# A fused mixer and feed-forward kernel: softplus steps between the first slot's conv taps, and a reordering around the last tile and the down sweeps

## The chip, the cores and the metric

The kernel runs on one core of one Trainium2 chip. A core has five engines that run side by side, each with a queue of its own in program order: TensorE (PE: matrix products), VectorE (DVE), ScalarE (ACT), GpSimd (POOL) and SyncE (SP, which here only issues DMA transfers). They meet through semaphores: an instruction waits until a counter has reached a value. The metric is the device time of one execution in microseconds.

## The reference

The input x has 2048 tokens of 512 features in fp32. Two blocks follow each other, each with a residual sum and a layer norm behind it:

```python
h = rmsnorm(x, ln1_w)
h = x + mamba2(h)                  # in-projection, conv of 4 taps + silu, dt = softplus(dt + dt_bias),
                                   # chunks of 128 tokens: decays exp(cumsum(dt*A)), att = (C B^T)*decay,
                                   # y = att @ (X*dt) + C @ state + D*X, gated by silu(z); out-projection
h2 = rmsnorm(h, ln2_w)
a = h + (silu(h2 @ gate.T) * (h2 @ up.T)) @ down.T     # MLP, 1792 wide
x = layernorm(x + a)
f = (silu(x @ W_gate.T) * (x @ W_up.T)) @ W_down.T     # FFN, 1376 wide
x = layernorm(x + f)
```

The state of the mixer runs from one chunk of 128 tokens to the next, 16 chunks in all.

## The kernel before, in words

Each fp32 operand of a large product is split into a high and a low part, and each product is made as three: high times high, low times high, high times low (L628 to L630 in the projections, L830 in the feed-forward units, L902 to L904 in the down steps). ACT mostly makes the high parts by a copy, DVE or POOL the low parts by a subtract.

**Mixer.** Eight tiles of 256 tokens, each of two slots of one chunk. In a slot PE makes the decays (L693 and L694, from at_hi and at_lo) and the scores (L700), then projects a part of the next tile (L628 to L630), then the out-projection of the chunk before and the outputs of this chunk (L717 to L726), and in the second slot it transposes the normalised tile after next (L639), which ACT and DVE split into hT_hi (L960) and hT_lo (L1321). Beside it DVE works off its own list: in slot 0 the state (L1401), the skip sum (L1411), the weighing of the scores (L1433), three steps that start the softplus of the next tile (L1329 to L1333), y_low (L1419), 12 conv taps (L1381), the residual sum h1b (L1426); in slot 1 the other 17 softplus steps on 128x8 tiles (L1345 to L1372), then weighing, y_low, six taps, the norm of the tile after next (L1314) and h1b. Each softplus step needs the one before it. ACT evacuates the projection, makes the silus of the conv (L955), loads the exp table (L1021) and makes at_hi (L1014, which needs the last softplus steps); POOL makes ldt (L1900), gate_y (L1881), cdec (L1906), xw (L1914), at_lo (L1862) and mdt (L1869). During the last three tiles the first four blocks of 256 tokens are made ready for the feed-forward part (xf L1503, transposed by PE at L822, split and summed by L1512 to L1527, L1805 and L1812).

**Feed-forward.** Four phases of 1024 tokens: two of MLP with 14 units each, two of FFN with 11. A unit is seven products of six matmuls (42 at L830); its weights come as slot_raw, whose low part slot_lo POOL makes in four pieces (L1787, low_of_weights). DVE forms the sums of a product u (L1608 to L1614) and the gated products (L1620 to L1630). The activations go out to memory (store_act) and come back as araw, of which ACT makes a_hi (L1153) and DVE a_lo (L1534). Behind the units of a phase come two sweeps of F down steps (12 matmuls each, L902 to L904), with the weights dn_raw split into dn_hi (L1123) and dn_lo; in the first sweep the next phase's tokens are made ready too, as four pairs at given steps (xf L1503, transposed at L822). POOL doubles the residual (L1887), and DVE adds it to the result (L1546).

What sets the order is the code: each engine's list is written out by hand, and SP issues all DMAs in one order, so that a wait in front of one holds back those behind it.

## Time and profile before

| | |
|---|---|
| time, median of 3 runs | 1112.0 us (1111.53 to 1112.2) |
| the profiled execution's own time | 1113.76 us |
| its span | 1112.0 us |
| PE busy | 1037.7 us (93%) |
| DVE, POOL, ACT busy | 744.8, 658.4, 483.0 us |

By place: the mixer starts up until 57 us, runs steady tiles of 34 us until 227, and its last tiles, in which the feed-forward part is made ready, until 308.7. The units of the four phases lie at 308.7 to 456.8, 542 to 677, 761 to 867 and 933 to 1039, each followed by its down sweeps; the last matmul ends at 1100.4. Times within the trace count from the span's start. An idle time in brackets stands ahead of the instruction that it delayed, with the instruction that ended it.

### The profile page before, as it was taken

The page shows a single profiled execution, that of the slowest core. Times are in us where ns is not written, and L with a number is a line of the kernel's source. Part 1 is how long each engine was busy: PE and PEld are TensorE (multiplying, and loading weights), DVE is VectorE, ACT ScalarE, POOL GpSimd, SP SyncE. Part 2 cuts the span into 40 slices and gives each one's busy share as a digit, 9 for nine tenths or more (in the row PEclk, how much of TensorE's full clock was granted, in tenths as well). Part 3 has the DMA queues.
Part 4 walks back from the last instruction along what each step waited for, and adds up shares of the span by engine and source line. Part 5 has one row for each costly group of instructions (what it writes and reads, how often), then busy time and mean ns, then how long its engine had stood idle before and what let it go on. Part 6 is the DMA issues. An engine that isn't in the chain of part 4 may idle for free. (4 is left out here: it accounts for less than half of the span.)

```text
span 1112.0 us, 15494 instructions
## 1 busy us (share of the span) xinstructions
PE 1037.7 (93%) x5074; PEld 855.2 (77%) x5074; DVE 744.8 (67%) x1398; ACT 483.0 (43%) x849; POOL 658.4 (59%) x619
## 2 busy tenths in 40 slices
PE   5799999988798999999999999999999999999995
PEld 4677777866577888778788887887888788888884
DVE  6788888899864555686356556764566786566645
ACT  5467676675633333542233345432333532334420
POOL 6443533526669776663877766638777536876500
PEclk9899999999899999999999999999999999999998
DMA  5110111212312333844333349453334834334733
GB/s 190 39 39 25 54 57 38 77 39 76 95 58 95 114 114 121 293 154 151 134 114 114 114 151 312 153 175 136 107 105 150 301 115 142 114 114 139 259 97 121
DMA packets 68038, 138.83 MB, mean 125 GB/s; under 512 B 7680, under 2 KB 14080, under 8 KB 67840
## 3 DMA queue, kind: packets, MB, share of 16 engines
q1 hardware_dynamic: 67968, 137.95, 36.9%
q8 instruction: 37, 0.61, 0.2%
q14 instruction: 33, 0.27, 0.1%
HBM read 99.12 MB, written 38.80 MB: 124 GB/s over the span
## 5 line engine op out<-in xcount | busy, mean ns | idle before, releaser
L1787 POOL TENSOR_TENSOR slot_lo<-slot_raw,slot_hi 128x448 fp32r<-128x448 f32 x200 | 228.1, 1172 | 120.2 <-ACT slot_hi L1111 120.2
L830 PE MATMUL bank<-hf_hi,slot_hi 128*128 128x512 f32 x700 | 274.1, 392 | 6.2 <-DVE u L1611 3.4
L830 PE MATMUL bank<-hf_hi,slot_lo 128*128 128x512 f32 x700 | 272.5, 389 | 0.0
L830 PE MATMUL bank<-hf_lo,slot_hi 128*128 128x512 f32 x700 | 272.4, 389 | 0.0
L902 PE MATMUL bank<-dn_hi,a_hi 128*128 128x512 f32 x400 | 158.2, 395 | 4.3 <-DVE a_lo L1534 4.3
L830 PEld LDWEIGHTS bank<-hf_hi,slot_hi 128*128 128x128 f32 x700 | 131.4, 188 | 36.1 <-DVE u L1611 5.3
L904 PE MATMUL bank<-dn_hi,a_lo 128*128 128x512 f32 x400 | 157.1, 393 | 0.0
L1534 DVE TENSOR_TENSOR a_lo<-araw,a_hi 128x512 fp32r<-128x512 f32 x100 | 102.3, 1032 | 81.5 <-ACT a_hi L1153 81.4
L903 PE MATMUL bank<-dn_lo,a_hi 128*128 128x512 f32 x400 | 156.8, 392 | 0.0
L830 PEld LDWEIGHTS bank<-hf_hi,slot_lo 128*128 128x128 f32 x700 | 131.4, 188 | 27.6
L830 PEld LDWEIGHTS bank<-hf_lo,slot_hi 128*128 128x128 f32 x700 | 131.4, 188 | 27.3 <-issue 0.5
L1153 ACT ACTIVATE a_hi<-araw 128x512 fp32r<-128x512 f32 x100 | 62.1, 630 | 129.6 <-PE bank L904 123.5
L628 PE MATMUL bank<-hT_hi,win_hi 128*128 128x256 f32 (+1 forms) x352 | 105.0, 298 | 14.3 <-ACT zs L947 7.6
L629 PE MATMUL bank<-hT_lo,win_hi 128*128 128x256 f32 (+1 forms) x352 | 100.6, 286 | 0.0
L630 PE MATMUL bank<-hT_hi,win_lo 128*128 128x256 f32 (+1 forms) x352 | 100.5, 286 | 0.0
L1180 ACT ACTIVATE sg<-bank 128x512 f32<-128x512 f32 x50 | 29.9, 599 | 158.3 <-PE bank L830 158.3
L1184 ACT ACTIVATE bank<-bank 128x512 f32<-128x512 f32 x50 | 29.1, 582 | 151.9 <-DVE bank L1626 151.9
L1111 ACT ACTIVATE slot_hi<-slot_raw 128x1792 fp32r<-128x1792 f32 x50 | 84.7, 1695 | 17.9 <-POOL slot_raw L1771 17.9
L902 PEld LDWEIGHTS bank<-dn_hi,a_hi 128*128 128x128 f32 x400 | 75.8, 189 | 20.8 <-DVE a_lo L1534 5.4
L904 PEld LDWEIGHTS bank<-dn_hi,a_lo 128*128 128x128 f32 x400 | 75.7, 189 | 16.0
L1608 DVE TENSOR_TENSOR u<-bank,u 128x512 f32<-128x512 f32 x50 | 34.6, 692 | 79.7 <-ACT u L1172 78.4
L903 PEld LDWEIGHTS bank<-dn_lo,a_hi 128*128 128x128 f32 x400 | 75.9, 190 | 15.5
(160 smaller groups left out, 1925.2 us busy)
## 6 DMA issues: line engine op xcount, KB each, us to landing
act_scratch<-prod SPq DMA_DIRECT2D x50, 512.0 KB, 2.9
araw<-act_scratch SPq DMA_DIRECT2D x100, 256.0 KB, 3.1
slot_raw<-in_w_gu SPq DMA_DIRECT2D x50, 384.0 KB, 3.8
dn_raw<-in_w_dn SPq DMA_DIRECT2D x50, 256.0 KB, 4.9
a<-in_w_gu SPq DMA_DIRECT2D x50, 128.0 KB, 3.1
xin<-in_x SPq DMA_DIRECT2D x16, 256.0 KB, 2.7
xres<-in_x SPq DMA_DIRECT2D x16, 256.0 KB, 2.6
h_scratch<-h1b SPq DMA_DIRECT2D x16, 256.0 KB, 2.8
```

What stands on the lines that cost most here:

```text
L628: nc.tensor.matmul(psum, ah, bh, start=start and i == 0, stop=False)
L629: nc.tensor.matmul(psum, ah, bl, start=False, stop=False)
L630: mm = nc.tensor.matmul(psum, al, bh, start=False, stop=stop and i == n - 1)
L830: mm = nc.tensor.matmul(psum[:], w[slot][:, wb, k, :], h[:, xb, k, :], start=start and k == 0 and i == 0, stop=k == 1 and i == 2, skip_gro ...
L902: nc.tensor.matmul(psum[:], a_hi[a][:, tok], dn_hi[p][:], start=f == 0, stop=False)
L903: nc.tensor.matmul(psum[:], a_hi[a][:, tok], dn_lo[p][:], start=False, stop=False)
L904: mm = nc.tensor.matmul(psum[:], a_lo[a][:, tok], dn_hi[p][:], start=False, stop=f == F - 1)
L1111: nc.scalar.activation(slot_hi[slot][:], slot_raw[slot][:].rearrange("p b (k m) -> p b k m", k=2), ACT.Copy).then_inc(wt_hi, 1)
L1153: nc.scalar.activation(a_hi[m % STEP_BUFS][:], araw[m % RAW_BUFS][:], ACT.Copy).then_inc(ahi_ready, 1)
L1534: V.tensor_tensor(a_lo[m % STEP_BUFS][:], araw[m % RAW_BUFS][:], a_hi[m % STEP_BUFS][:].bitcast(F32), ALU.subtract).then_inc(alo_ready, 1)
L1608: V.tensor_tensor(u2[i][:], b2[:], u2[i][:], ALU.add).then_inc(u2_ready, 1)
L1787: G.tensor_tensor(lo[:, part], w[:, part], hi[:, part].bitcast(F32), ALU.subtract).then_inc(wt_lo, 1)
```

## The change

It touches seven places.

1. The 17 later softplus steps move from the second slot into the first, between its conv taps: one behind each of the first six taps, two behind each of the other six. In tile 5 a step of a norm root comes with each of the last six pairs. In the second slot the steps of the norm root of the tile after next now stand between the taps, two at a time.
2. ACT makes at_hi of the next tile's first chunk ahead of the last two conv silus, not behind them.
3. Last tile: DVE updates the state ahead of the skip sum, POOL's gate_y moves behind ldt and at_lo, and two of the four pieces of slot_lo of units 1 and 2 go from POOL to DVE, behind L1626 of the unit before; PE waits for both.
4. SP issues araw of steps 4 and 5 in the last unit of a phase, the first two pairs of phase 1 earlier, the residual loads one per step, and the stores and loads of the second sweep in two parts.
5. ACT makes the third a_hi of a phase in its last unit, ahead of the dn_hi copies, which move to the first down step.
6. POOL's slot_lo of the second unit of the next phase moves behind the doubling of the residual.
7. DVE normalises the first pair of phase 1 in phase 0's last unit but one, and the second pair of each phase one step earlier.

```diff
-                    if ph == 0 and f == F - 3:
+                    if f == F - 1:
+                        for n in range(2):
+                            load_act(ph, 0, RAW_BUFS + n)
                     store_act(g)
...
+                    if ph == 0 and f == F - 4:
                         after_mixer()
...
-                    if f == F - 2 and ph < NPH - 1:
+                    if f == (F - 2 if ph else F - 4) and ph < NPH - 1:
                         load_pair(ph + 1, 0)
                         load_pair(ph + 1, 1)
...
-                        if s == 0 and f == 4:
-                            for c in range(CPF):
-                                load_res(ph, 0, c)
-                        if n + RAW_BUFS < 2 * F:
+                        if s == 0 and 4 <= f < 4 + CPF:
+                            load_res(ph, 0, f - 4)
+                        if 2 <= n < 2 * F - RAW_BUFS:
                             load_act(ph, (n + RAW_BUFS) // F, (n + RAW_BUFS) % F)
...
-                        if s == 1 and f == 9:
-                            for c in range(CPF):
+                        if s == 1 and 8 <= f < 10:
+                            for c in (2 * (f - 8), 2 * (f - 8) + 1):
                                 store_y(ph, 0, c)
...
-                pe.wait_ge(wt_lo, 4 * (g + 1))
+                pe.wait_ge(wt_lo, 4 * (g + 1) - 2 * min(g, 2))
+                if ph == 0 and 1 <= u <= 2:
+                    pe.wait_ge(shared_lo, 2 * u)
...
                 def late():
                     if here == NT1 - 2:
                         high_of_pair(0, 2)
-                        decay_inputs(i.next(), 0, 1 - parity(i))
+                    decay_inputs(i.next(), 0, 1 - parity(i))
...
                 if u == F - 1:
-                    for n in range(2):
+                    for n in range(3):
                         high_of_act(ph, n)
...
                 F, n = FS[ph], s * FS[ph] + f
-                if n + 2 < 2 * F:
+                if 0 < n < 2 * F - 2:
                     high_of_act(ph, n + 2)
+                if s == 0 and f == 0:
+                    highs_of_down(ph, 3)
...
+                    def small_steps():
+                        soft.step()
+                        soft.step()
+                        if root is not None:
+                            root.step()
+
+                    conv_pair(i.next(), 0, soft.step)
+                    if here == NT1 - 2:
+                        normalize_pair(0, 1)
+                    conv_pair(i.next(), 2, small_steps)
+                    soft.rest()
...
-                    softplus_rest(i.next(), root.step if ahead else lambda: None)
                     weigh(i, c)
...
-                        if normed(ph + 1) and f == pair_steps(ph)[j] - 2:
+                        if normed(ph + 1) and j and f == pair_steps(ph)[j] - 2 - (j == 1):
                             normalize_pair(ph + 1, j)
...
+            def low_of_weights(g):
...
+                dve.wait_ge(wt_hi, g + 1)
+                n = BLOCKS * BW // 4
+                for k in range(2, 4):
+                    part = slice(k * n, (k + 1) * n)
+                    V.tensor_tensor(lo[:, part], w[:, part], hi[:, part].bitcast(F32),
+                                    ALU.subtract).then_inc(shared_lo, 1)
...
             def end_of_mixer(u, k):
 
+                if u < 2 and k == 1:
+                    low_of_weights(u + 1)
...
+                        if ph == 0 and f == F - 2 and k == 0:
+                            normalize_pair(1, 0)
...
-                for k in range(4):
+                for k in range(2 if 1 <= g <= 2 else 4):
...
+                if s == 1 and f == F - 2:
+                    low_of_weights(U0[ph] + F + 1)
...
-            gate_y(end.next(-1), CPT - 1, 1 - b)
             weigh_dt(end, 0)
             low_decay(end, 1, b)
+            gate_y(end.next(-1), CPT - 1, 1 - b)
```

Line numbers in what follows are those of each kernel's own file. On DVE, in the first slot of tile 6, the end of the 12 taps (acc) and the residual sum h1b stood so before:

```order
L1381 SCALAR_TENSOR_TENSOR acc_137<-u,par,acc_137 128x256
L1381 SCALAR_TENSOR_TENSOR acc_138<-u,par,acc_138 128x256
L1426 TENSOR_TENSOR h1b_189<-bank,xres_187 128x512
L1512 TENSOR_TENSOR x_196<-x_196,bank 128x256
L1514 TENSOR_TENSOR x_196<-x_196 128x256
```

and stand so in the changed kernel:

```order
L1374 SCALAR_TENSOR_TENSOR dt_w<-dt_p,dt_s 128x8
L1378 SCALAR_TENSOR_TENSOR dts_164<-dt_w,dt_m 128x8
L1402 SCALAR_TENSOR_TENSOR acc_137<-u,par,acc_137 128x256
L1381 TENSOR_TENSOR das<-dts_164,neg_a 128x8
L1385 CAST das_hi_167<-das 128x8
L1402 SCALAR_TENSOR_TENSOR acc_138<-u,par,acc_138 128x256
L1387 TENSOR_TENSOR das_lo_169<-das,das_hi_167 128x8
L1447 TENSOR_TENSOR h1b_189<-bank,xres_187 128x512
```

The last five of the 17 softplus steps (L1374 to L1387, before L1359 to L1372) have come between the last taps, and h1b, which PE's L700 waits for at this place, follows the last of them.

On ACT, at the end of the second slot of a steady tile, the conv silus (xbc), at_hi of the next tile and the hT_hi copies stood so before:

```order
L947 ACTIVATE zs_154<-bank 128x256 x2
L955 ACTIVATE xbc_153<-acc_139,par 128x256
L955 ACTIVATE xbc_153<-acc_140,par 128x256
L1014 ACTIVATE at_hi<-tri,das_hi_167 128x128 x4
L1021 ACT_TABLE_LOAD
L1021 ACTIVATE warm<-one 128x1
L960 ACTIVATE hT_hi<-bank 128x4x128 x2
```

and now:

```order
L952 ACTIVATE zs_154<-bank 128x256 x2
L1019 ACTIVATE at_hi<-tri,das_hi_167 128x128 x4
L960 ACTIVATE xbc_153<-acc_139,par 128x256
L960 ACTIVATE xbc_153<-acc_140,par 128x256
L1026 ACT_TABLE_LOAD
L1026 ACTIVATE warm<-one 128x1
L965 ACTIVATE hT_hi<-bank 128x4x128 x2
```

The four at_hi copies stand in front of the last two silus; the table load and hT_hi follow the silus at once.

On ACT, in the last unit and the first down steps of phase 1, the copies a_hi, dn_hi and the activations of the unit (sg, bank) stood so before:

```order
L1172 ACTIVATE u_1_198<-bank 128x512
L1153 ACTIVATE a_hi_218<-araw_209 128x512
L1153 ACTIVATE a_hi_219<-araw_210 128x512
L1180 ACTIVATE sg_202<-bank 128x512
L1184 ACTIVATE bank<-bank 128x512
L1123 ACTIVATE dn_hi<-dn_raw 128x512 x3
L1153 ACTIVATE a_hi_217<-araw_211 128x512
L1153 ACTIVATE a_hi_218<-araw_212 128x512
```

and now:

```order
L1176 ACTIVATE u_1_198<-bank 128x512
L1157 ACTIVATE a_hi_218<-araw_209 128x512
L1157 ACTIVATE a_hi_219<-araw_210 128x512
L1157 ACTIVATE a_hi_217<-araw_211 128x512
L1184 ACTIVATE sg_202<-bank 128x512
L1188 ACTIVATE bank<-bank 128x512
L1127 ACTIVATE dn_hi<-dn_raw 128x512 x3
L1157 ACTIVATE a_hi_218<-araw_212 128x512
```

The third a_hi (from araw_211) has moved from behind three dn_hi copies to a place ahead of the unit's sg.

## Rows read from the trace of the kernel before

**Rows 1.** Page part 1, whole span: busy us, share, instructions.

```profile
PE 1037.7 (93%) x5074; PEld 855.2 (77%) x5074; DVE 744.8 (67%) x1398; ACT 483.0 (43%) x849; POOL 658.4 (59%) x619
```

**Rows 2.** Windows view, two stages: length, busy per engine, PEclk, DMA share.

```profile
227.00:308.70 81.70, 64.55 (x366) 51.30 (x365) 72.09 (x151) 51.91 (x111) 47.65 (x39) 0.92 0.22 71
...
933.00:1039.00 106.00, 106.00 (x468) 87.53 (x467) 66.97 (x104) 38.59 (x51) 81.27 (x86) 1.00 0.42 143
```

**Rows 3.** Windows view of two stretches at a lower granted clock.

```profile
286.60:293.40 6.80, 6.11 (x18) 4.75 (x17) 4.38 (x8) 5.24 (x10) 2.52 (x4) 0.50 0.50 154
...
685.90:689.30 3.40, 3.40 (x10) 2.63 (x9) 1.75 (x2) 1.49 (x3) 2.45 (x3) 0.50 1.02 336
```

**Rows 4.** PE's waits, 57 to 240: waiter, releaser, us in total, times, longest.

```profile
PE bank L693 <- ACT at_hi L1014: 9.9, 6, 1.9
PE bank L628 <- DVE hT_lo L1321: 0.9, 3, 0.3
```

**Rows 5.** Timeline, ACT, 175 to 210: start, us, instruction, [idle before, releaser].

```profile
175.40 1.26 ACT L1014 ACTIVATE at_hi<-tri,das_hi 128x128 fp32r<-128x128 f32 x4
...
207.93 0.91 ACT L955 ACTIVATE xbc<-acc,par 128x256 f32<-128x256 f32 x2 [2.25 <-DVE acc L1381]
```

**Rows 6.** Timeline, DVE and POOL, 191 to 198.

```profile
191.20 2.07 DVE L1381 SCALAR_TENSOR_TENSOR acc<-u,par,acc 128x256 f32<-128x256 f32 x5 [0.42 <-ACT acc L944]
...
196.82 0.17 DVE L1353 TENSOR_SCALAR dt_p<-dt_z 128x8 f32<-128x8 f32 x1
...
197.03 1.28 DVE L1356 SCALAR_TENSOR_TENSOR dt_p<-dt_p,dt_z 128x8 f32<-128x8 f32 x1
...
197.00 1.29 POOL L1900 TENSOR_TENSOR ldt<-ldt,mdt 128x512 f32<-128x512 f32 x1 [8.87 <-ACT ldt L1038]
```

**Rows 7.** PE's waits, 240 to 345.

```profile
PE bank L822 <- DVE xf L1503: 4.4, 3, 2.9
PE bank L693 <- POOL at_lo L1862: 4.1, 1, 4.1
...
PE bank L830 <- POOL slot_lo L1787: 2.9, 1, 2.9
PE bank L700 <- DVE h1b L1426: 1.2, 1, 1.2
```

**Rows 8.** Timeline, DVE, 274 to 285: first and last of 17 softplus steps.

```profile
274.93 0.87 DVE L1345 TENSOR_SCALAR dt_w<-dt_e 128x8 f32<-128x8 f32 x1
...
284.25 0.17 DVE L1372 TENSOR_TENSOR das_lo<-das,das_hi 128x8 fp32r<-128x8 f32 x1
```

**Rows 9.** Timeline, POOL and DVE, 335 to 338.

```profile
335.07 4.43 POOL L1787 TENSOR_TENSOR slot_lo<-slot_raw,slot_hi 128x448 fp32r<-128x448 f32 x4
...
336.76 0.69 DVE L1626 TENSOR_TENSOR bank<-bank,u 128x512 f32<-128x512 f32 x1
```

**Rows 10.** PE's waits of five stretches: 440:500, 540:560, 670:700, 860:885, 1040:1050.

```profile
PE bank L822 <- DVE xf L1503: 4.0, 4, 1.4
...
PE bank L830 <- DVE u L1611: 1.7, 1, 1.7
...
PE bank L902 <- DVE a_lo L1534: 1.8, 1, 1.8
...
PE bank L902 <- DVE a_lo L1534: 2.1, 1, 2.1
...
PE bank L902 <- DVE a_lo L1534: 0.4, 1, 0.4
```

**Rows 11.** Timeline, POOL and DVE, 538 to 545.

```profile
538.45 4.48 POOL L1787 TENSOR_TENSOR slot_lo<-slot_raw,slot_hi 128x448 fp32r<-128x448 f32 x4 [1.81 <-ACT slot_hi L1111]
...
544.28 0.69 DVE L1546 TENSOR_TENSOR res<-bank,res 128x512 f32<-128x512 f32 x1 [9.06 <-POOL res L1887]
```

**Rows 12.** Timeline, ACT, 681 to 685.

```profile
681.49 1.88 ACT L1123 ACTIVATE dn_hi<-dn_raw 128x512 fp32r<-128x512 f32 x3 [2.23 <-DMA dn_raw<-in_w_dn]
683.27 1.13 ACT L1153 ACTIVATE a_hi<-araw 128x512 fp32r<-128x512 f32 x2
```

More of the change, by code:

```diff
@@ L375, in build @@
         h1_squared, h1_step = sem("h1_squared"), sem("h1_step")
+        shared_lo = sem("shared_lo")
         sums_ready, wt_hi, wt_lo, down_hi, down_lo = (sem("sums_ready"), sem("wt_hi"), sem("wt_lo"), sem("down_hi"),
@@ L1071, in mixer_slot @@
                     decay_inputs(i, c + 1, parity(i))
-                elif here != NT1 - 2:
-                    decay_inputs(i.next(), 0, 1 - parity(i))
                 load_exp_table(i.of(CPT, c + 1))
@@ L1186, in unit, with highs_of_down @@
                     high_of_weights(g + 2)
-                if u >= F - 3:
-                    for f in range(F):
-                        if units_before(ph, f) == u - (F - 4):
-                            high_of_down(ph, f)
+                if F - 3 <= u < F - 1:
+                    highs_of_down(ph, u - (F - 4))
+            def highs_of_down(ph, freed):
+                for f in range(FS[ph]):
+                    if units_before(ph, f) == freed:
+                        high_of_down(ph, f)
             def end_of_mixer(u, k):
@@ L1448, in mixer_slot @@
                         y_low(prev, pc)
[L1449 to L1452 removed]
+                    soft = Softplus(i.next())
+                    root = h1_root(0) if here == NT1 - 3 else None
+                    def small_steps():
[4 more added lines that the diff above has]
+                    conv_pair(i.next(), 0, soft.step)
+                    if here == NT1 - 2:
+                        normalize_pair(0, 1)
+                    conv_pair(i.next(), 2, small_steps)
+                    soft.rest()
+                    if root is not None:
                         root.rest()
                         normalize_pair(0, 0)
[L1455 to L1461 removed]
                     if not start:
@@ L1472, in mixer_slot, with root_steps @@
                     y_low(prev, pc)
-                    conv_pair(i.next(), PART0)
+                    def root_steps():
+                        root.step()
+                        root.step()
+                    conv_pair(i.next(), PART0, root_steps if ahead else lambda: None)
                     if ahead:
@@ L1666, in _ @@
             root = norm_root(Tile(1))
-            softplus_rest(Tile(0), root.step)
+            Softplus(Tile(0)).rest(root.step)
             conv_pair(Tile(0), 2)
@@ L1685, in _ @@
             normalize_pair(0, 3)
+            update_state(end.next(-1), CPT - 1)
             add_skip(end.next(-1), CPT - 1, 1 - pb)
-            update_state(end.next(-1), CPT - 1)
             low_of_sums(0, 2)
@@ L1846, in down_step @@
                         low_of_sums(ph + 1, j)
-                for v in range(2):
-                    if s == 1 and f == 1:
-                        sums_of_weights(U0[ph] + F + v)
-                        low_of_weights(U0[ph] + F + v)
+                if s == 1 and f == 1:
+                    sums_of_weights(U0[ph] + F)
+                    low_of_weights(U0[ph] + F)
+                    sums_of_weights(U0[ph] + F + 1)
+                if s == 1 and f == F - 2:
+                    low_of_weights(U0[ph] + F + 1)
             def over_queries(v):
```

93 lines of the change are left out of this document (48 added, 45 removed).

## Prediction

> **What bounds the kernel now.** I read the page's engine line first, then the windows view by stage, then PE's waits of each stage, then the timeline around each wait. PE is busy 1037.7 of 1112.0 us [rows 1]: the reader is to see that all other engines together can give back at most the 74.3 us in which PE stands still. The change takes no matmul away, so each gain must come out of those idle times or out of stretches in which PE works at the lower clock. The windows view shows the weakest stage: from 227 to 308.7, PE is busy 64.55 of 81.70 us, at a mean granted clock of 0.92 [rows 2]. Elsewhere the waits are small and named: 9.9 us in six waits for at_hi and 0.9 in three for hT_lo in the steady tiles [rows 4], and some 10 us around the down sweeps [rows 10].
>
> **Steady tiles: +1.4 us.** The four at_hi copies took 1.26 us at the tile's end, ahead of hT_hi [rows 5]. Now they stand ahead of the last two silus, where ACT was idle for 2.25 us waiting for a tap [rows 5]. They need das_lo, which is now done a slot earlier. So hT_hi and hT_lo come over 1 us earlier and the 0.9 us of waits on hT_lo [rows 4] go; the cover is that idle time, and without it the silus would be up to 1.26 us later. The six at_hi waits stand in front of each second chunk: ACT makes at_hi there behind silus that wait for the taps of the first slot, and these taps now carry softplus steps. A tap takes 2.07 / 5 = 0.41 us and a free step 0.17 [rows 6], and a step beside a tap adds less, as the tap does not depend on it; but each wait there may grow by some tenths. Against that POOL's mdt and at_lo no longer fall late in the slot. I take +0.5 for both together, and -2 to +2 as bounds. Sum 0.9 + 0.5 = 1.4, from -1 to +3.
>
> **Tiles 5 to 7, 227 to 308.7: +6.8 us.** Before, the 17 steps of tile 6's second slot run from 274.93 to 284.25 + 0.17 = 284.42, 9.5 us [rows 8], against 17 x 0.17 = 2.9 us if each took what a free one does [rows 6]. Behind them stand the weighing and xf, and PE waits for xf three times, 4.4 us in all, the longest 2.9 [rows 7]. With the steps gone from there, xf is ready some 7 us earlier, before PE asks. I count 3.6 of the 4.4 us, the longest and the one right behind it. PE then also ran at half its clock from 286.6 to 293.4 [rows 3], after it had waited those 3.6 us. PE was busy for 6.11 us there; half of that, 3.0 us, comes back if it doesn't wait. On the other side, the steps are now in the first slot in front of h1b: eleven of them, up to 11 x 0.17 = 1.9 us, stand between the last six taps and delay h1b by what the taps do not cover, 1.5 us as I estimate, and L700 waits for h1b already, 1.2 us [rows 7]. The norm of the pair and the state follow behind, so not all of it is lost: I take -0.6 for the first slot. At the last tile PE waits 4.1 us for at_lo [rows 7], which POOL makes behind gate_y and ldt. With gate_y behind them the wait shortens, by 4.1 us at most, but PE needs at_hi as well, and the rest of the queues in front of unit 0 stays; I take +0.8. Sum 3.6 + 3.0 - 0.6 + 0.8 = 6.8, from 0 (all of it is eaten by later waits before unit 0) to 9.
>
> **Pieces of slot_lo on DVE: -1.6 us.** Unit 2 waits 2.9 us for POOL's slot_lo [rows 7]: four pieces in 4.43 us, 1.1 each [rows 9]. Now POOL makes two, and DVE two behind L1626, which starts as the unit's last product ends and takes 0.69 [rows 9]. DVE queues L1630 and the next unit's u behind them. The trace has no such subtract on DVE that stands free; L1626 has the same number of columns within a tenth and takes 0.69. So PE waits 0.1 + 0.6 + 2 x 0.6 = 1.9 us at unit 2, where it waited 2.9, but also at unit 1, where it did not wait. With POOL at work beside it, a piece may last as long as a POOL operation: 1.28 against 0.17 us is what a DVE step took that began beside ldt [rows 6]. I take 2.3 for unit 1 and 2.2 for unit 2: 2.9 - 4.5 = -1.6, from -4 (each DVE piece waits for a POOL piece) to 0.
> The Trainium skill speaks against this edit too: "Perfetto Trace Analysis", section "Optimizing Scalar/DVE Operations", says that VectorE and GpSimd share an SBUF read port, so that moving work between them might not help. By it the two halves would come one after the other and unit 1 would lose all that unit 2 gains, which is about the -4 end. The 1.28 us step agrees with it in kind; no row shows it for slot_lo.
>
> **Feed-forward: +12.3 us**, six places of one kind, where a chain got going late.
> - Phase 0's down sweep waits four times for xf, 4.0 us, the longest 1.4 [rows 10]. The first two pairs are now normalised earlier, the first within the units; their loads come two units earlier. I count 1.4 + 1.0 = +2.4; bounds 1 and 4.
> - The first units of phases 1 and 2: at 548 PE waits 1.7 us for u [rows 10], and as long at 767. DVE's u stands behind the last residual sums, which waited 9.06 us for POOL's doubling [rows 11], and that stood behind 4.48 us of slot_lo [rows 11]. With slot_lo behind the doubling, DVE is done 4 us earlier, and the wait goes: 2 x 1.7 = +3.4. slot_lo then ends later by the doubling, but it is for the second unit, 42 matmuls behind the first: a matmul takes 106.00 / 468 = 0.2265 us at full speed [rows 2], so 9.5 us. Bounds 1.7 and 3.4.
> - Step 2 of the down sweeps of phases 1 and 2 waits 1.8 and 2.1 us for a_lo [rows 10]: ACT makes its a_hi at 683.27 behind dn_hi copies that waited 2.23 us for their DMA [rows 12]. Now a_hi is made in the unit before. Each wait was followed by a stretch at half the clock; at 685.9 it lasted 3.4 us, with 10 matmuls where 0.2265 us each would make 15 [rows 3]. That is 5 x 0.2265 = 1.1 us by the count, 1.7 by halving. I take 1.4 for phase 1 and 0.8 for phase 2: 1.8 + 1.4 + 2.1 + 0.8 = +6.1, from 3.5 to 7.2.
> - Phase 3's 0.4 [rows 10] likewise: +0.4.
> 2.4 + 3.4 + 6.1 + 0.4 = 12.3, from 7 to 15. SP's edits I cost at nothing else: what hides them is that araw is needed four steps (4 x 12 matmuls, 10.9 us) after its load is issued. If that cover goes, a late araw costs PE a wait per step.
>
> **Sum.** 1.4 + 6.8 - 1.6 + 12.3 = 18.9. From the profiled execution's own time, 1113.76 - 18.9 = 1094.9 us; that execution lies 1.8 above the median of the runs, 1112.0, so the forecast for a median is 1093.
>
> **Rivals.**
> *R1, the mixer gives nothing.* Late h1b in each first slot eats what the second slots gain, and PE falls to the lower clock at another place. For it: L700 and xf wait in a row there already [rows 7]. Against it: 9.5 us of steps leave the slot with the longest waits. 18.9 - 1.4 - 6.8 = 10.7: 1113.8 - 10.7 - 1.8 = 1101.
> *R2, slower: the small steps meet POOL.* A step that begins beside a POOL operation took 1.28 us, not 0.17 [rows 6]. In the first slot POOL makes at_lo and mdt and others while the taps run. If four of the 17 steps are caught in each tile, that is 4 x 1.1 = 4.4 us, less some 0.7 that, as I estimate, h1b has to spare, 3.7 in each of seven tiles, 26 us: 1112 - 18.9 + 26 = 1119. It decides from 18.9 / 7 + 0.7 = 3.4 us per tile, three steps caught. For it: the 9.5 us of rows 8. Against it: POOL was idle 8.87 us before ldt [rows 6], a stretch in which most first-slot taps fall.
> The Trainium skill states the mechanism in "SBUF — State Buffer", section "Who interferes with whom": a VectorE instruction with two SBUF inputs contends with a GpSimd one that reads SBUF, and one of them fully blocks. The trace agrees, 1.28 against 0.17 us; the taps have two SBUF inputs as well, so that the page does not make the steps worse off than their neighbours.
> *R3, SP's new order holds transfers back.* araw of steps 4 and 5 wait for a free buffer in front of store_act, and the transfers are dense there: at 685.9 the DMA share is 1.02 [rows 3], and dn_raw was late by 2.23 us [rows 12]. If half of the feed-forward's gain goes, 18.9 - 6.1 = 12.8: 1113.8 - 12.8 - 1.8 = 1099.
>
> **How the numbers follow.** The forecast has 62 in 100, R1 18, R3 8, R2 9, and 3 for all of it cancelling. The forecast's own range is 1087 to 1099, from the bounds of its terms, which will not all fall one way. The range for 8 in 10 is 1086 to 1104: it takes in R1 and R3 and leaves out R2. Faster by over 0.2%, about what can be told from no change here (2.2 us): 62 + 18 + 8 = 88; within 0.2%: 3; slower: 9.
>
> **What would show it.** Right: no PE wait for xf of over 1 us between 280 and 290, and a granted clock of full speed there; no waits at 548 and 767 nor for a_lo at step 2; units 1 and 2 each waiting some 2 us for shared slot_lo. Wrong: waits of L700 for h1b above 3 us in every tile, softplus steps of over 1 us between taps, at_hi waits longer than 1.9, or new waits for araw or dn_hi in the down sweeps.

## The result and the profile after

The changed kernel takes 1107.81 us (median of 8 runs, 1106.46 to 1110.03), the kernel before, run beside it, 1112.43 (1111.13 to 1114.06): a ratio of 0.9955, 95% interval 0.9945 to 0.9965. It is faster by some 5 us; 19 were forecast, and 1107.81 lies above the range of 1086 to 1104. The profiled execution took 1107.01 us, against 1113.76 before, so that pair of traces shows 6.8 us, somewhat more than the medians.

The engine line on the page of the changed kernel, to be read beside [rows 1]:

```profile
PE 1039.5 (94%) x5074; PEld 856.1 (77%) x5074; DVE 721.7 (65%) x1402; ACT 483.1 (44%) x849; POOL 657.9 (60%) x615
```

PE does the same work (1039.5 against 1037.7 us busy), so the idle time went from 74.3 to 65.8 us. PE's list of 5074 matmuls is the same in both kernels, in the same order. So each matmul of the one trace has its counterpart in the other, and the difference of their starts, read at the borders of the stages, tells what each stage gained or lost. Borders are times of the trace before; negative is faster:

| stage (us in the trace before) | forecast | in the trace |
|---|---|---|
| start, to 62 | 0 | +0.2 |
| steady tiles, 62 to 229 | -1.4 | -2.8 |
| tiles 5 to 7, 229 to 308.7 | -6.8 | -1.5 |
| units 0 to 2, 308.7 to 345 | +1.6 | +3.9 |
| other units of phase 0, to 456 | 0 | +0.4 |
| phase 0's pairs, 456 to 490 | -2.4 | -2.3 |
| first units of phase 1, 490 to 552 | -1.7 | -2.0 |
| phase 1 with its step 2, 552 to 765 | -3.2 | -3.1 |
| first units of phase 2, 765 to 772 | -1.7 | -2.0 |
| phase 2 with its step 2, 772 to 905 | -2.9 | +1.5 |
| 905 to 960 | 0 | +1.3 |
| phase 3, from 960 | -0.4 | -0.7 |
| sum | -18.9 | -7.0 |

(The sum is taken before rounding.) Three stages hold nearly the whole miss: tiles 5 to 7 (5.3 us), units 0 to 2 (2.3) and phase 2 (4.4), 12.0 against 11.9 us; the small rows beside them nearly cancel. PE's waits (waiter, releaser, us in total, times, longest) show what stands there now. In the steady tiles and tile 5, 57 to 240, to be read beside [rows 4]:

```profile
PE bank L696 <- ACT at_hi L1019: 10.7, 6, 2.4
PE bank L703 <- DVE h1b L1447: 2.0, 1, 2.0
```

The waits for hT_lo are gone, those for at_hi have grown from 9.9 to 10.7 us, and a wait of 2.0 us for h1b is new. From 240 to 345, beside [rows 7]:

```profile
PE bank L833 <- issue: 4.9, 2, 3.0
PE bank L703 <- DVE h1b L1447: 2.9, 1, 2.9
PE bank L696 <- ACT at_hi L1019: 2.5, 1, 2.5
PE bank L825 <- DVE xf L1532: 2.0, 2, 1.5
```

Of xf's 4.4 us 2.0 are left and of at_lo's 4.1 a wait of 2.5 for at_hi; but h1b costs 2.9, not 1.2, and there are two waits in front of a unit (L833), not one. Phase 0's pairs (440 to 500) and phase 2's first steps (860 to 885), beside [rows 10]:

```profile
PE bank L907 <- DVE a_lo L1563: 1.1, 1, 1.1
PE bank L825 <- DVE xf L1532: 1.0, 1, 1.0
```

```profile
PE bank L907 <- DVE a_lo L1563: 2.6, 1, 2.6
```

The waits for u at 548 and 767 and those at step 2 no longer appear; a wait of 2.6 us in phase 2 is new, at step 3. Four stretches at half the clock follow such waits (start and end, length, busy us and instructions of PE, PEld, DVE, ACT, POOL, then the granted clock), as [rows 3] show two of before:

```profile
228.70:235.50 6.80, 5.88 (x21) 4.84 (x22) 3.70 (x12) 1.34 (x3) 5.16 (x5) 0.50 0.24 77
273.10:279.90 6.80, 6.10 (x22) 4.74 (x23) 5.89 (x16) 3.26 (x6) 2.79 (x4) 0.50 0.22 78
320.90:324.30 3.40, 3.40 (x9) 2.64 (x8) 0.18 (x1) 1.03 (x2) 0.00 (x0) 0.50 0.69 223
873.80:877.20 3.40, 3.40 (x8) 2.72 (x9) 2.81 (x1) 1.32 (x4) 2.92 (x1) 0.50 0.51 154
```

The one that [rows 3] show at 286.6 is gone, and so is that at 685.9. But one stands now at 228.7, where there was none before, one at 273.1 that is twice as long as that of before at the same place (272.9 to 276.3), one in unit 1, and one behind the new wait in phase 2. A fifth, 300.4 to 303.8, stood before too, at 303.6.

**Tile 5.** The timeline of DVE in the kernel before, the first of the 12 taps and h1b (start, us, engine, line, operation, tiles, count, [idle before, releaser]):

```profile
222.02 0.47 DVE L1381 SCALAR_TENSOR_TENSOR acc<-u,par,acc 128x256 f32<-128x256 f32 x1
...
229.14 0.69 DVE L1426 TENSOR_TENSOR h1b<-bank,xres 128x512 f32<-128x512 f32 x1
```

and of DVE and PE in the changed kernel:

```profile
219.46 0.47 DVE L1402 SCALAR_TENSOR_TENSOR acc<-u,par,acc 128x256 f32<-128x256 f32 x1
...
227.56 1.41 DVE L1532 SCALAR_TENSOR_TENSOR xf<-xf,h_rstd,ln_row 128x512 f32<-128x512 f32 x2
228.89 0.68 DVE L1447 TENSOR_TENSOR h1b<-bank,xres 128x512 f32<-128x512 f32 x1
...
229.62 2.07 PE L703 MATMUL bank<-xbc 128*128 128x512 f32 x2 [2.01 <-DVE h1b L1447]
```

From the first tap to the start of h1b it takes 9.4 us, where it took 7.1 before: the 17 softplus steps add 2.3 us, as the last taps, with three small steps behind each, start 0.75 us apart, where a tap alone takes 0.41 [rows 6]. Behind the taps come the rest of the norm root and xf, and only then h1b, for which L703 waits. Before, h1b ended at 229.83 and L700 started at 230.05 without a wait. Now PE comes to this place 2.6 us earlier, by what the steady tiles gained, and h1b ends only 0.3 us earlier. PE then works through 6.8 us at half its clock.

**Tile 6.** The same view of the kernel before, 260 to 271:

```profile
260.52 5.06 DVE L1381 SCALAR_TENSOR_TENSOR acc<-u,par,acc 128x256 f32<-128x256 f32 x5
...
267.70 2.45 DVE L1381 SCALAR_TENSOR_TENSOR acc<-u,par,acc 128x256 f32<-128x256 f32 x6
270.07 0.68 DVE L1426 TENSOR_TENSOR h1b<-bank,xres 128x512 f32<-128x512 f32 x1
```

and of the changed kernel, 260 to 274:

```profile
260.91 1.26 DVE L1402 SCALAR_TENSOR_TENSOR acc<-u,par,acc 128x256 f32<-128x256 f32 x1
262.09 1.00 DVE L1358 TENSOR_SCALAR dt_w<-dt_e 128x8 f32<-128x8 f32 x1
...
268.71 0.47 DVE L1402 SCALAR_TENSOR_TENSOR acc<-u,par,acc 128x256 f32<-128x256 f32 x1
...
273.07 0.68 DVE L1447 TENSOR_TENSOR h1b<-bank,xres 128x512 f32<-128x512 f32 x1
...
260.40 1.49 POOL L1909 TENSOR_TENSOR at_lo<-tri,das_lo 128x512 fp32r<-128x512 f32 x1
...
273.80 2.07 PE L703 MATMUL bank<-xbc 128*128 128x512 f32 x2 [2.90 <-DVE h1b L1447]
```

The taps begin at 260.91, beside POOL's at_lo: the first takes 1.26 us, and the first softplus step behind it 1.00, not 0.17. But before the change the taps stood beside the same work of POOL, and five of them took 5.06 us. From the first tap to the start of h1b it takes 12.2 us, 9.6 before. Of these 2.6 us the first six taps, with six steps among them and xf behind, account for 0.6 (7.8 us against 7.2), and the last six taps with their eleven steps for 2.0 (268.71 to 273.07, 4.4 us against 2.4); there POOL is idle until 272.22. PE waits 2.90 us for h1b, where it waited 1.2 [rows 7].

### The profile page after: what moved, and what is told of

Its sections match the earlier page's. It is cut to its first block, busy times and chain, and to the rows that moved or that the text cites. A ratio compares the mean times of both kernels' runs of the same rounds, so it can differ in the third digit from the quotient of the medians.

```text
span 1105.3 us, 15494 instructions
## 1 busy us (share of the span) xinstructions
PE 1039.5 (94%) x5074; PEld 856.1 (77%) x5074; DVE 721.7 (65%) x1402; ACT 483.1 (44%) x849; POOL 657.9 (60%) x615
## 4 chain that ended last, share of the span: by engine, by line
PE 48%; DVE 4%; POOL 2%; DMA 2%; ACT 1%; issue 1%; SPq 0%; DVEq 0%; ACTq 0%
PE bank L833 29%; PE bank L907 6%; PE bank L908 6%; PE bank L909 6%; DVE a_lo L1563 1%; DMA dn_raw<-in_w_dn 1%; POOL slot_lo L1832 1%; POOL hf_lo L1857 1%; DMA out<-res 1%; DVE xf L1532 0%; DMA slot_raw<-in_w_gu 0%; PE bank L825 0%; DVE x L1543 0%; ACT hf_hi L1146 0%; DVE res L1627 0%
## 5 line engine op out<-in xcount | busy, mean ns | idle before, releaser
L1832 POOL TENSOR_TENSOR slot_lo<-slot_raw,slot_hi 128x448 fp32r<-128x448 f32 x196 | 223.8, 1174 | 110.8 <-ACT slot_hi L1115 110.7
L833 PE MATMUL bank<-hf_hi,slot_hi 128*128 128x512 f32 x700 | 275.1, 393 | 5.3 <-issue 4.9
L833 PE MATMUL bank<-hf_hi,slot_lo 128*128 128x512 f32 x700 | 273.2, 390 | 0.0
L833 PE MATMUL bank<-hf_lo,slot_hi 128*128 128x512 f32 x700 | 273.2, 390 | 0.0
L833 PEld LDWEIGHTS bank<-hf_hi,slot_hi 128*128 128x128 f32 x700 | 131.8, 188 | 36.5 <-issue 6.2
L1563 DVE TENSOR_TENSOR a_lo<-araw,a_hi 128x512 fp32r<-128x512 f32 x100 | 106.9, 1080 | 79.7 <-ACT a_hi L1157 79.6
L833 PEld LDWEIGHTS bank<-hf_hi,slot_lo 128*128 128x128 f32 x700 | 131.8, 188 | 27.8
L833 PEld LDWEIGHTS bank<-hf_lo,slot_hi 128*128 128x128 f32 x700 | 131.7, 188 | 27.4 <-issue 0.5
L631 PE MATMUL bank<-hT_hi,win_hi 128*128 128x256 f32 (+1 forms) x352 | 108.0, 307 | 10.5 <-ACT zs L952 4.8
L1947 POOL TENSOR_TENSOR ldt<-ldt,mdt 128x512 f32<-128x512 f32 x16 | 21.1, 1319 | 117.5 <-ACT ldt L1043 117.5
L1838 POOL TENSOR_TENSOR dn_lo<-dn_raw,dn_hi 128x512 fp32r<-128x512 f32 x50 | 70.7, 1442 | 28.7 <-ACT dn_hi L1127 28.7
```

Of the source, the lines that this page charges most:

```text
L631: nc.tensor.matmul(psum, ah, bh, start=start and i == 0, stop=False)
L833: mm = nc.tensor.matmul(psum[:], w[slot][:, wb, k, :], h[:, xb, k, :], start=start and k == 0 and i == 0, stop=k == 1 and i == 2, skip_gro ...
L1563: V.tensor_tensor(a_lo[m % STEP_BUFS][:], araw[m % RAW_BUFS][:], a_hi[m % STEP_BUFS][:].bitcast(F32), ALU.subtract).then_inc(alo_ready, 1)
L1832: G.tensor_tensor(lo[:, part], w[:, part], hi[:, part].bitcast(F32), ALU.subtract).then_inc(wt_lo, 1)
L1838: G.tensor_tensor(dn_lo[p][:], dn_raw[p][:], dn_hi[p][:].bitcast(F32), ALU.subtract).then_inc(down_lo, 1)
```

## The experiments

Times are medians of the runs; because chips differ by up to 2.3 us, the ratio to the kernel before on the same chip decides (the changed kernel: 0.9955). The stages come from the traces as above, one trace for each kernel; at places that an edit does not touch they differ too, by up to 2.4 us in the start (to 62), so that a stage is read as an edit's effect only where the edit works.

**The split of slot_lo undone.** The timeline of the changed kernel first, of DVE, POOL and PE in units 0 to 2:

```profile
319.33 1.15 DVE L1735 TENSOR_TENSOR slot_lo<-slot_raw,slot_hi 128x448 fp32r<-128x448 f32 x2
...
337.13 2.19 DVE L1735 TENSOR_TENSOR slot_lo<-slot_raw,slot_hi 128x448 fp32r<-128x448 f32 x2
...
334.85 2.24 POOL L1832 TENSOR_TENSOR slot_lo<-slot_raw,slot_hi 128x448 fp32r<-128x448 f32 x2
...
337.74 1.10 POOL L1812 TENSOR_TENSOR slot_raw<-slot_raw,a 128x256 f32<-128x256 f32 x1
...
320.58 0.52 PE L833 MATMUL bank<-hf_hi,slot_hi 128*128 128x512 f32 x1 [1.94 <-issue]
...
339.42 0.47 PE L833 MATMUL bank<-hf_hi,slot_hi 128*128 128x512 f32 x1 [2.98 <-issue]
```

```diff
-                pe.wait_ge(wt_lo, 4 * (g + 1) - 2 * min(g, 2))
-                if ph == 0 and 1 <= u <= 2:
-                    pe.wait_ge(shared_lo, 2 * u)
+                pe.wait_ge(wt_lo, 4 * (g + 1))
...
-                if u < 2 and k == 1:
-                    low_of_weights(u + 1)
...
-                for k in range(2 if 1 <= g <= 2 else 4):
+                for k in range(4):
```

> The changed kernel with one edit undone: POOL again makes all four pieces of slot_lo of units 1 and 2. Theory: the split put a wait of 1.9 us in front of unit 1, and a half-clock stretch of 3.4 us behind it (320.9 to 324.3); the two together moved PE back by 3.8 us there, and unit 2's wait of 2.98 us stayed as long as before. Without the split unit 1 starts without a wait, unit 2 waits about 2.9 us again, and the time falls by 3.5 to 4.2 us against the changed kernel's 1107.8, to about 1104. Rival: the clock falls at this place in any case, since PE has just left a stretch of waits; then only the 1.9 us come back, and the time is about 1106.

It took 1104.97 us, a ratio of 0.9925 (0.9904 to 0.9945). In its trace the stage from 308.7 to 345 is as long as before, to 0.01 us, so all 3.9 us came back. The windows view of the stretch that was at half the clock, and PE's waits from 300 to 345:

```profile
320.90:324.30 3.40, 3.40 (x17) 2.82 (x16) 1.55 (x3) 2.20 (x3) 2.27 (x4) 1.00 0.32 123
...
PE bank L833 <- POOL slot_lo L1828: 2.9, 1, 2.9
```

The stretch runs at full clock here, with 17 matmuls where there were 9, so the rival falls; no other trace without the split has a half-clock stretch in unit 1 either. The split lost in unit 1 and won nothing in unit 2. In unit 1 DVE's two pieces were fast (1.15 us), but they begin behind L1655, at the very end of the unit before, so PE waited 1.94 us where it had not waited at all. In unit 2 they met POOL's sums and took 2.19 us, and PE waited 2.98, as long as before, though POOL had done its own half by 337.09. The profile names no releaser for these two waits ("issue"), but each ends 0.1 us behind DVE's pieces, at 320.48 and 339.32.

**The early araw undone.** First the changed kernel, ACT, DVE and PE at step 3 of phase 2:

```profile
869.12 0.63 ACT L1127 ACTIVATE dn_hi<-dn_raw 128x512 fp32r<-128x512 f32 x1 [3.75 <-DMA dn_raw<-in_w_dn]
...
870.61 0.63 ACT L1157 ACTIVATE a_hi<-araw 128x512 fp32r<-128x512 f32 x1
...
870.75 0.42 DVE L1541 TENSOR_TENSOR x<-x,bank 128x256 f32<-128x256 f32 x1 [4.67 <-ACT x L1138]
...
873.78 0.79 PE L907 MATMUL bank<-dn_hi,a_hi 128*128 128x512 f32 x1 [2.65 <-DVE a_lo L1563]
```

and the row for dn_raw in the view of DMAs (KB each, us from issue to landing), of the changed kernel, 860 to 874, and of the kernel before, 869 to 883, which is the same place of the program:

```profile
dn_raw<-in_w_dn SPq DMA_DIRECT2D x1, 256.0 KB, 8.0
...
dn_raw<-in_w_dn SPq DMA_DIRECT2D x1, 256.0 KB, 5.3
```

The load of the last dn_raw takes 8.0 us, not 5.3; ACT waits 3.75 us for it, with the pair's hf_hi and x and a_hi queued behind, and DVE's a_lo then stands behind the sums of the pair.

```diff
-                    if f == F - 1:
-                        for n in range(2):
-                            load_act(ph, 0, RAW_BUFS + n)
                     store_act(g)
...
-                        if 2 <= n < 2 * F - RAW_BUFS:
+                        if n + RAW_BUFS < 2 * F:
```

> The changed kernel with one edit undone: araw of steps 4 and 5 is loaded in the first two down steps again, not in the last unit. Theory: these two loads, 256 KB each, go out ahead of the last unit's store and of the fifth group of dn_raw, and in phase 2 this dn_raw lands 2.7 us later than before against the unit's end; ACT's dn_hi holds back the a_hi behind it, and PE waits 2.65 us and then works at half its clock. Without the edit this dn_raw lands earlier, PE's wait at 871 is under 0.7 us, phase 2's down sweep keeps its 3.8 us of gain, and the time falls by 4 to 5 us, to about 1103. Rival: the araw loads that come later cost as much in steps 4 and 5, as they did before the change; then PE waits there for araw by a_lo, and the time stays within 1 us of 1107.8.

It took 1111.25 us, a ratio of 0.9985 (0.9971 to 0.9998): slower than the changed kernel by 3 us. In phase 2 the theory held in part: the last dn_raw lands after 6.1 us, not 8.0, and the wait of 2.65 us is gone. But the rival was right about the rest. ACT's timeline in phase 0, and PE's waits from 462 to 492 and from 860 to 885:

```profile
468.64 0.63 ACT L1154 ACTIVATE a_hi<-araw 128x512 fp32r<-128x512 f32 x1 [2.90 <-DMA araw<-act_scratch]
...
PE bank L904 <- DVE a_lo L1560: 2.6, 1, 2.6
...
PE bank L904 <- DVE a_lo L1560: 0.3, 1, 0.3
```

ACT waits 2.90 us for araw, and PE 2.6 us for a_lo behind it. From 456 to 490 the trace is 3.2 us slower than the changed kernel's, in phase 1 1.5 us, and in phase 2 it gains 2.1, not 4 to 5. So the early loads pay; what costs is ACT's order behind them (below).

**h1b first.**

```diff
-                    conv_pair(i.next(), 2, small_steps)
-                    soft.rest()
+                    if here == NT1 - 2:
+                        conv_pair(i.next(), 2)
+                    else:
+                        conv_pair(i.next(), 2, small_steps)
+                        soft.rest()
+                    if not start:
+                        add_residual(prev, pc)
                     if root is not None:
                         root.rest()
                         normalize_pair(0, 0)
-                    if not start:
-                        add_residual(prev, pc)
                     if here == NT1 - 2:
                         sums_of_pair(0, 1)
+                        soft.rest()
```

> The changed kernel with the residual sum h1b put ahead of what follows the taps in the first slots of tiles 5 and 6: in tile 5 ahead of the rest of the norm root and of xf, in tile 6 ahead of the last ten softplus steps, which then stand behind the sums of the pair and not between the last six taps. Theory: late h1b is what costs 5.0 us at 228 to 236 and 2.3 us at 262 to 273 in the changed kernel (L703 waits 2.0 and 2.9 us, each followed by a stretch of 6.8 us at half the clock). With h1b ahead, the wait in tile 5 goes wholly, that in tile 6 falls by about 2 us, the stretches go or get shorter, and the time falls by 4 to 7 us, to 1101 to 1104. Rival: PE waits for the next late piece instead (xf in tile 5, state and skip sum in tile 6) and falls to half its clock just the same; then the time stays within 1.5 us of 1107.8.

It took 1107.05 us, a ratio of 0.9938 (0.9916 to 0.9959), which can't be told from the changed kernel. PE's timeline in tiles 5 and 6 (its waits), and DVE and POOL in tile 6's second slot:

```profile
233.25 0.38 PE L631 MATMUL bank<-hT_hi,win_hi 128*128 128x256 f32 x1 [1.68 <-ACT acc L949]
...
269.43 1.13 PE L703 MATMUL bank<-xbc 128*128 128x512 f32 x2 [0.90 <-DVE h1b L1447]
272.00 0.36 PE L631 MATMUL bank<-hT_hi,win_hi 128*128 128x256 f32 x1 [1.45 <-DVE hf_lo L1552]
...
282.07 8.06 DVE L1402 SCALAR_TENSOR_TENSOR acc<-u,par,acc 128x256 f32<-128x256 f32 x6
...
281.56 3.38 POOL L1861 TENSOR_TENSOR hf_lo<-x,hf_hi 128x1280 fp32r<-128x1280 f32 x1
```

Tile 5 is better by 2.6 us (229 to 262), though PE waits 1.68 us for acc in place of h1b. In tile 6 the wait for h1b shrinks from 2.90 to 0.90, but 1.45 us for hf_lo take its place, and in the second slot the six taps, which now start with POOL's hf_lo, take 8.06 us (4.51 in the changed kernel, where they began as it ended). The stage 280 to 308.7 is 2.2 us worse for it. Late h1b was thus the cause of most of what tile 5 lost, and in tile 6 no more than the first of several late pieces.

**All three.**

> The changed kernel with the split of slot_lo undone, the early araw loads undone and h1b first in tiles 5 and 6. If the three costs lie at different places and are independent, as the theory has it, their gains add: 3.8 + 4.4 + 5.5 = 13.7 us, a time of about 1094, which is what was forecast for the change. If each only moves a wait to the next place, less than half of this comes, and the time is over 1101.

It took 1106.47 us, a ratio of 0.9944 (0.9927 to 0.9960): the 1094 falls, since two of its three terms had not come when tried alone. That gains at different places add is not refuted by it: the three ratios measured alone add up to 0.9938. The split undone gave its 3.9 us again, tiles 5 to 7 were better by 2.8, and phase 2 by 1.9; the late araw took it back, 3.5 us in phase 0 and 1.8 in phase 1.

**dn_hi one step later.**

```diff
-                if s == 0 and 1 <= f <= 4:
-                    late = [d for d in range(F) if units_before(ph, d) == 4]
-                    if f <= len(late):
-                        high_of_down(ph, late[f - 1])
...
+                late = [d for d in range(F) if units_before(ph, d) == 4]
+                if s == 0 and F == F_MLP and 1 <= f <= len(late):
+                    high_of_down(ph, late[f - 1])
...
+                if s == 0 and F == F_FFN and 2 <= f <= 1 + len(late):
+                    high_of_down(ph, late[f - 2])
```

(the second behind the work on the pair; POOL's dn_lo alike).

> The changed kernel with one thing moved: in the phases of 11 units, ACT makes the last dn_hi, and POOL the dn_lo that belongs to it, one down step later and behind that step's work on the next phase's pair. Theory: in the changed kernel PE's wait of 2.65 us at 871 and the half-clock stretch behind it come from ACT's queue: dn_hi, whose DMA came 3.75 us late, stands in front of the pair's hf_hi and of a_hi, though it is for the sweep's last step. With it behind them, the wait at step 3 falls below 0.7 us, and the early araw loads stay: 3.5 to 4.5 us less than the changed kernel's 1107.8, about 1104. Rival: araw and xf are as late as dn_raw, since the same transfers hold all of them back; then PE waits for a_lo as long as before, and the time stays within 1 us.

It took 1104.13 us, a ratio of 0.9934 (0.9917 to 0.9950). ACT's timeline, and PE's waits from 855 to 895:

```profile
864.09 0.58 ACT L1133 ACTIVATE hf_hi<-bank 128x512 fp32r<-128x512 f32 x1
...
865.04 0.63 ACT L1157 ACTIVATE a_hi<-araw 128x512 fp32r<-128x512 f32 x1
868.00 1.28 ACT L1146 ACTIVATE hf_hi<-x 128x1280 fp32r<-128x1280 f32 x1 [2.33 <-POOL x L1851]
869.18 0.61 ACT L1127 ACTIVATE dn_hi<-dn_raw 128x512 fp32r<-128x512 f32 x1
...
PE bank L907 <- DVE a_lo L1564: 1.3, 2, 0.7
```

dn_hi now stands at 869.18 without a wait in front of it, hf_hi and a_hi passed ahead of it, and the 2.65 us are gone without a change to any transfer: it was ACT's order. Two waits of 0.7 us for a_lo appear later in the sweep, so that 880 to 905 gains 2.8 us, less than the 3.5 expected. This trace has gains elsewhere that the edit has no part in: unit 1 still waits 1.94 us, but no half-clock stretch follows, and the stage 308.7 to 345 is 1.6 us shorter than in the changed kernel.

**That and the split undone.**

> The late dn_hi and the slot_lo split undone, together, in the changed kernel. Theory: the two costs lie at different places (unit 1, and step 3 of phase 2), so their gains add: 3.8 + 4.0, a time of about 1100, and PE's stage table shows both. Rival: they do not add, and it stays at the 1105.0 of the split undone alone.

It took 1103.16 us, a ratio of 0.9922 (0.9905 to 0.9938): a smaller gain than the two alone add up to (0.9904), by about as much as the intervals allow. The phase 2 gain is there in full (3.1 us). The split's gain is cut, as unit 2's wait of 2.9 us was followed by a half-clock stretch in this trace (337.5 to 340.9), and the stage 308.7 to 345 is 1.6 us over that of before.

**at_hi alone, on the kernel before.**

```diff
                 def late():
                     if here == NT1 - 2:
                         high_of_pair(0, 2)
-                        decay_inputs(i.next(), 0, 1 - parity(i))
+                    decay_inputs(i.next(), 0, 1 - parity(i))
+                    if here == NT1 - 2:
                         high_of_weights(0)
...
-                elif here != NT1 - 2:
-                    decay_inputs(i.next(), 0, 1 - parity(i))
```

> The kernel before with one edit of the change alone: ACT makes at_hi of the next tile ahead of the last two silus in every tile; the softplus steps stay in the second slot. Theory: the 2.8 us that the changed kernel gained in the steady tiles (62 to 229) come from this move, by way of the earlier hT_hi and hT_lo; it needs no earlier softplus, since das_lo was done before the last silus anyway. So the steady tiles get 2 to 3 us shorter, the rest stays, and the time is about 1109.5 to 1110.5. Rival: the softplus between the first taps brings it, by taking 17 steps out of the second slot; then the steady tiles gain under 1 us here, or the silus behind at_hi get late.

It took 1109.30 us, a ratio of 0.9977 (0.9964 to 0.9991). The steady tiles got 2.8 us shorter, as in the changed kernel, with the softplus where it was. PE's wait for at_hi, 57 to 240:

```profile
PE bank L693 <- ACT at_hi L1014: 9.1, 6, 1.9
```

It is 9.1 us, against 10.7 with the softplus between the taps: the moved steps cost some 0.3 us at the second chunk of each steady tile, and the stage is as long all the same. In the steady tiles, then, the move of the softplus bought nothing.

**Tile 5 as before.**

```diff
+                    if here == NT1 - 3:
+                        conv_pair(i.next(), 0, root.step)
+                        conv_pair(i.next(), 2, root.step)
+                        root.rest()
+                        normalize_pair(0, 0)
+                    else:
+                        conv_pair(i.next(), 0, soft.step)
...
                     root = norm_root(i.next(2)) if ahead else None
+                    if here == NT1 - 3:
+                        Softplus(i.next()).rest(root.step)
```

> The changed kernel with tile 5 alone as it was before: its 17 softplus steps stand in the second slot again, and its first slot has the steps of the norm root alone between the taps. Theory: the 5.0 us lost at 229 to 236 come from h1b, which in tile 5 stands behind the taps with three small steps each, the rest of the root and xf; tile 5 as before loses nothing there, and of the changed kernel's net 3.0 us in tile 5 (4.98 - 1.31 - 0.70) 2.5 to 3.0 come back, while tile 6 keeps its own: a time of about 1105. Rival: PE had the gain only because it was late: without the loss in tile 5, tile 6's waits grow, and the time stays within 1 us of 1107.8.

It took 1104.21 us, a ratio of 0.9929 (0.9910 to 0.9948). Tile 5 (229 to 262) is better by 3.7 us than in the changed kernel, 0.7 better than before. Tiles 6 and 7 (262 to 308.7) give 1.3 of it back, by a wait of 3.3 us for hf_lo (0.7 in the changed kernel). So the theory held for tile 5, and the rival for a third of it. A wait of 3.1 us for hf_lo stands there also in the two traces with late dn_hi, whose mixer is that of the changed kernel, so it need not be this edit's doing.

**The best of it together.** The split undone, the late dn_hi, and tile 5 as before:

> The changed kernel with three things together: the slot_lo split undone, the late dn_hi of the 11-unit phases, and tile 5 as before (softplus in its second slot). Each alone gave 2.8, 3.7 and 3.6 us against the changed kernel's 1107.8. Theory: they lie at three places, unit 1, step 3 of phase 2 and tile 5's first slot, and the gains add up to about 10 us, less what half-clock stretches at other places take back (the first two together gave 4.6, not 6.5): 1098 to 1101. Rival: PE falls behind at the next late piece, and the time stays at the 1103 of the first two.

It took 1098.87 us (1097.68 to 1101.44), a ratio of 0.9870 (0.9853 to 0.9886): clear of the changed kernel's 0.9945 to 0.9965, and better than both kernels. The engine line of its page:

```profile
PE 1033.2 (94%) x5074; PEld 851.9 (78%) x5074; DVE 724.3 (66%) x1398; ACT 483.7 (44%) x849; POOL 663.0 (60%) x619
```

Against the changed kernel the trace gained 3.9 us in units 0 to 2, 3.0 from 880 to 905, 3.7 in tile 5, with 1.2 given back in tiles 6 and 7.

**h1b ahead of the last six taps**, in place of tile 5 as before:

```diff
+                    early = NT1 - 3 <= here <= NT1 - 2
+                    if early:
+                        add_residual(prev, pc)
                     conv_pair(i.next(), 2, small_steps)
```

> The changed kernel with the slot_lo split undone, the late dn_hi, and in the first slots of tiles 5 and 6 h1b ahead of the last six conv taps, so that no softplus step of these taps stands in front of it; everything else of the softplus stays as changed. Theory: late h1b alone makes the loss in tile 5 (5.0 us at 229 to 236) and most of that in tile 6 (2.3 us at 262 to 273); L703's waits of 2.0 and 2.9 us go to under 0.5, and 4 to 6 us come off the 1103.2 of the first two edits: 1097 to 1099, less than the kernel with tile 5 as before. Rival: the taps themselves are what is late, so that the silus, at_hi or xf behind them take the wait over (as xf and the state did with h1b ahead of the rest of the root only); then it is 1101 or more.

It took 1100.97 us, a ratio of 0.9887 (0.9870 to 0.9903): slower than expected, and not better than tile 5 as before. Most of the distance to that kernel is not this edit's: unit 2's wait of 2.9 us was followed by a half-clock stretch here and not there, 1.7 us, while tiles 5 to 7 differ by 0.3 us. PE's waits, 226 to 345:

```profile
PE bank L631 <- DVE hf_lo L1550: 3.9, 1, 3.9
...
PE bank L631 <- ACT acc L947: 1.7, 1, 1.7
```

No wait for h1b is left. In tile 5 a wait of 1.7 us for acc stands in its place and 2.6 of 3.0 us come back; in tile 6 PE waits 3.9 us for hf_lo where it waited 2.9 for h1b, and 262 to 280 gains 0.6 us only. In tile 6 no single late piece is the cause: with h1b out of the way, the next piece of the same list is waited for. The list is longer by 2.6 us than before, 2.0 of them by the eleven last softplus steps; a run that takes only these steps out of tile 6 was not made.

## Why the prediction was wrong

**Tiles 5 to 7** failed at the term of the first slot, "-0.6". What goes out of the second slot was right in kind: 280 to 290, the waits for xf and the half-clock stretch, gave 5.3 us of 3.6 + 3.0 = 6.6, and the last tile's order 1.8 of 0.8; that the two together, 7.1, are near the forecast 7.4 is partly luck. But tile 6's first slot lost 2.7 us, not 0.6. The eleven steps that the prediction counted added 2.0 us ahead of h1b, not the 1.5 that was to be left after what the taps cover, and the six steps ahead of them, which it did not count, 0.6. Little of this was absorbed, as the term assumed: PE's wait for the pair's xf behind the first six taps grew from 0.9 to 1.5 us, L703's from 1.2 to 2.9, and the half-clock stretch behind it from 3.4 to 6.8, for which the term had nothing. And tile 5 lost 3.0, which the sum had at nothing. There the steps came on top of a norm root and an xf ahead of the same h1b, and a half-clock stretch of 6.8 us stood behind the wait. That is R1's mechanism, late h1b with a lower clock at another place, at a chance of 18; it was sized for the mixer as a whole, and the steady tiles did not take part.

**Pieces of slot_lo**: the waits were near (2.3 and 2.2 us forecast, 1.94 and 2.98 measured: 4.9 against 4.5 in sum), the term was not. It left the clock out, which cost 2 us more in unit 1 in this trace, and it believed that a second half on DVE shortens unit 2; that half starts no earlier than L1655, and POOL was beside it. The -4 end of the range was where it came out, but not by the road that stood for that end: in unit 1 the pieces took 0.6 us each, as estimated. (The estimate's basis was looser than it says: 448 columns are an eighth fewer than L1626's 512, not within a tenth.) The rule of the Trainium skill weighed there ("Perfetto Trace Analysis", section "Optimizing Scalar/DVE Operations"), that moving work between the two engines might not help, the trace bears out in unit 2: the two pieces took 2.19 us beside POOL's sums, against 1.15 in unit 1.

**Phase 2**: step 2's wait and its half-clock stretch went, for 3.8 us, against 2.9 forecast. The step that failed is "SP's edits I cost at nothing else". They made the last dn_raw late, and behind it in ACT's list stood what the next step needed; the cover named there, four steps, was for araw and not for dn_raw. The load took 8.0 us, ACT waited 3.75 us in front of its dn_hi, and PE 2.65 us at step 3, with a half-clock stretch behind, which was worth nothing in the sum and cost 4.5 us; a later wait of 0.7 us for a_lo brings 880 to 905 to 5.3. R3 had the queue but not the place; that the 6.2 us which it left of the feed-forward's 12.3 are near the 6.9 that came from 345 on is a match of the number alone.

**Right**: the steady tiles' mechanism (at_hi ahead of the silus, hT_lo's waits gone), at 2.8 us twice the size, which the at_hi run shows to be the whole cause, though the term's +0.5 for the second chunks did not come, as these waits grew; phase 0's pairs (2.3 of 2.4), the two waits for u (4.0 of 3.4), phase 1's step 2 (3.1 of 3.2), phase 3. R2 did not come: the small steps took 0.15 to 0.19 us each where POOL was idle, as the row with 8.87 us [rows 6] had it; in tile 6 four of the 17 took 0.68 to 1.00.

Of the signs named, those for being right came, except that unit 2 waited 3 us. Of those for being wrong, the at_hi wait above 1.9 us came (2.4, the first), and in phase 2 the late dn_hi, which is where the loss lay.

Not explained is a loss of 1.7 us in units (345 to 456, and 905 to 960), of which the waits show 0.4.

## What to carry to other kernels

Work that leaves a slow slot has to be priced in the slot that takes it, tile by tile: the special tiles, with a norm root or another load in the same list, have less room than the steady ones, and there the same edit lost where it was free elsewhere. When loads are moved ahead in a queue, look at which load they push back and at what stands behind its consumer in that engine's list; an operation that is needed ten steps later should not stand in front of one that is needed next. A half handed to another engine is only as early as that engine's place for it.

## What the runs showed of the hardware

A wait of the same length at the same place was followed by a half-clock stretch in some traces and not in others: unit 2's 2.9 us was so in the traces of early araw undone, h1b first, late dn_hi with the split undone, and h1b ahead of the taps (the stage 308.7 to 345 longer by 1.4 to 1.6 us for it), and not in the other eight, among them those of the changed kernel, the split undone and the combination. Unit 1's 1.94 us, in the five traces with the split, was so in four and not in that of late dn_hi (the stage 2.3 us over that of before, not 3.9). In tile 5 the same wait of 2.0 us for h1b was followed by 6.8 us at half the clock in the traces of the changed kernel and the split undone, where the tile lost 3.0 and 3.1 us, and by 3.4 us in three others with the same tile 5, where it lost 1.8 to 1.9. A term for the clock therefore has a spread of its own, here 1.2 to 1.6 us for each wait of 2 to 3 us, and the gains by stage above carry it; what decides between the two is not shown.

A DVE operation with both inputs in SBUF beside a long POOL operation can take several times its own length: one tap took 3.16 us in the h1b-first run (its longest; the usual is 0.48). It began 0.5 us behind a POOL operation of 3.38 us and ended 0.3 us after that one.
